# A macaron block (FFN, attention, FFN) on one core: the first two gate and up tiles computed in halves of 256 tokens

**Profiler page.** The page is one execution under the profiler, slowest core; times in us unless marked ns, Lnnn a source line. Parts: engine busy times, 40 slices in busy tenths (PEclk is TensorE's granted clock), DMA queues, the critical chain, the costliest instruction groups (busy, mean ns, idle before and its releaser), DMA issues.

```text
span 485.6 us, 7749 instructions
## 1 busy us (share of the span) xinstructions
PE 467.7 (96%) x2442; PEld 297.7 (61%) x2442; DVE 310.7 (64%) x666; ACT 345.2 (71%) x652; POOL 67.7 (14%) x136
## 2 busy tenths in 40 slices
PE   5999999999999999999899899999999999999993
PEld 3666656565566566556898665655665665655652
DVE  6456668787787866669798955566455655554344
ACT  3798777888778868884667356676668566866674
POOL 4332801400050002121211101000100010000000
PEclk9999999999999999999999999999999999999998
DMA  8992331222023200000000000011000200020002
GB/s 279 358 317 93 111 123 42 68 69 58 22 65 86 59 1 0 1 1 1 1 0 2 2 0 1 0 43 45 1 1 0 86 1 0 0 88 0 2 1 92
DMA packets 22469, 25.75 MB, mean 53 GB/s; under 512 B 2464, under 2 KB 12960, under 8 KB 22432
## 3 DMA queue, kind: packets, MB, share of 16 engines
q1 hardware_dynamic: 22432, 25.30, 16.4%
HBM read 21.10 MB, written 4.19 MB: 52 GB/s over the span
## 4 chain that ended last, share of the span: by engine, by line
PE 87%; DVE 4%; ACT 4%; issue 1%; DMA 1%; SPq 0%; ACTq 0%; DVEq 0%
PE bank L479 64%; PE bank L496 12%; PE bank L559 3%; PE bank L408 3%; PE bank L607 2%; PE bank L387 1%; PE bank L584 1%; DMA stage<-in_L_ffn_w_up_dram 1%; PE bank L597 1%; ACT inter L714 1%; DVE doubled L941 1%; ACT signs L716 1%; ACT t_xhi L672 1%; PE bank L429 1%; DVE stage L1187 0%
## 5 line engine op out<-in xcount | busy, mean ns | idle before, releaser
L950 DVE SCALAR_TENSOR_TENSOR inter<-bank,up_scale,inter 128x512 f32<-128x512 f32 (+1 forms) x86 | 64.6, 751 | 94.0 <-PE bank L479 86.4
L941 DVE SCALAR_TENSOR_TENSOR doubled<-signs,inter 128x512 int16<-128x512 int8 (+1 forms) x116 | 80.6, 695 | 54.6 <-ACT signs L689 27.3
L682 ACT ACTIVATE inter<-bank,silu_scale 128x512 f32<-128x512 f32 (+1 forms) x88 | 60.6, 689 | 66.6 <-PE bank L479 63.4
L479 PE MATMUL bank<-t_xhi,t_wgate 128*128 128x512 f32 (+1 forms) x348 | 103.5, 419 | 0.8 <-ACT t_xhi L672 0.8
L479 PE MATMUL bank<-t_xhi,t_wup 128*128 128x512 f32 (+1 forms) x348 | 98.2, 403 | 0.0
L479 PE MATMUL bank<-t_xlo,t_hgate 128*128 128x512 f16 (+1 forms) x348 | 89.7, 380 | 0.0
L479 PE MATMUL bank<-t_xlo,t_hup 128*128 128x512 f16 (+1 forms) x348 | 89.4, 379 | 0.0
L695 ACT ACTIVATE ints<-doubled 128x512 int8<-128x512 int16 (+1 forms) x116 | 72.6, 626 | 7.8 <-DVE doubled L941 7.7
L479 PEld LDWEIGHTS bank<-t_xhi,t_wgate 128*128 128x128 f32 (+1 forms) x348 | 63.9, 186 | 18.4 <-ACT t_xhi L672 1.1
L479 PEld LDWEIGHTS bank<-t_xhi,t_wup 128*128 128x128 f32 (+1 forms) x348 | 64.5, 185 | 16.7
L689 ACT ACTIVATE signs<-inter 128x512 int8<-128x512 f32 (+1 forms) x86 | 53.2, 619 | 14.1 <-DVE inter L950 13.8
(11 more groups left out here) (102 smaller groups left out, 474.6 us busy)
## 6 DMA issues: line engine op xcount, KB each, us to landing
stage<-in_L_ffn_w_gate_dram SPq DMA_DIRECT2D x20, 256.0 KB, 5.5
stage<-in_L_ffn_w_up_dram SPq DMA_DIRECT2D x20, 256.0 KB, 3.9
stage<-in_L_ffn_w_down_dram SPq DMA_DIRECT2D x20, 256.0 KB, 4.6
out_dram<-x_res SPq DMA_DIRECT2D x15, 256.0 KB, 2.0
x_res<-in_L_attn_x_dram SPq DMA_DIRECT2D x3, 1024.0 KB, 9.3
x_res<-in_L_attn_x_dram SPq DMA_DIRECT2D x4, 256.0 KB, 3.8
stage<-in_L_ffn_w_gate_dram SPq DMA_DIRECT2D x2, 192.0 KB, 5.1
stage<-in_L_ffn_w_up_dram SPq DMA_DIRECT2D x2, 192.0 KB, 4.8
```

The costliest lines, as they stand in the source:

```text
L479: last = nc.tensor.matmul(to[0:isz[i], 0, :], w[:, k, P * i:P * i + isz[i]], m.xt[part][:, k, :], start=(opens and k == 0), stop=(closes a ...
L682: nc.scalar.activation(inter[0:n, i % 2, :], bank[GATE_BANK + i % 2][0:n, 0, :], ACT.Silu, scale=silu_scale[0:n, i:i + 1] if m.ternary els ...
L941: nc.vector.scalar_tensor_tensor(doubled[0:n, p, :], signs[0:n, p, :], -0.5, inter[0:n, p, :], ALU.mult, ALU.add).then_inc(s.doubled, 1)
L950: nc.vector.scalar_tensor_tensor(inter[0:n, i % 2, :], bank[UP_BANK + i % 2][0:n, 0, :], up_scale[0:n, i:i + 1] if m.ternary else 2.0, int ...
```

**Timings so far.**

| | before |
|---|---|
| median of 3 runs | 488.24 us (487.86 to 488.74) |
| the profiled execution: its time, its span | 487.38 us, 485.6 us |
| TensorE busy (matmul) | 467.7 us, 96% |
| ScalarE, VectorE, GpSimd busy | 345.2 us, 310.7 us, 67.7 us |
| share of the chain that ended last: TensorE | 87% |
| DMA queues' share of the span | 16.4% |

**Computes.**

```python
def _L0_ffn_ref(x, w_gate, w_up, w_down):      # w_gate, w_up: 1376 x 512; w_down: 512 x 1376
    xf = x.astype(jnp.float32) / 128.0
    gate = jnp.einsum('bsh,ih->bsi', xf, w_gate)
    up = jnp.einsum('bsh,ih->bsi', xf, w_up)
    inter = jax.nn.silu(gate) * up
    inter_q = jnp.trunc(jnp.clip(inter * 128.0, -128.0, 127.0)).astype(jnp.int8)
    down = jnp.einsum('bsi,hi->bsh', inter_q.astype(jnp.float32), w_down)
    return jnp.trunc(jnp.clip(down * 128.0, -128.0, 127.0)).astype(jnp.int8)

def _L0_attn_ref(x):
    q = jnp.transpose(x, (2, 0, 1))
    scores = jnp.einsum('lnc,lmc->lnm', q, q) / scale
    prob = jax.nn.softmax(scores, axis=-1)
    msg = jnp.einsum('lnm,lmc->lnc', prob, q)
    return x + jnp.transpose(msg, (1, 2, 0))

x = x + 0.5 * _L0_ffn_ref(_layernorm(x, axis=-1), w_gate, w_up, w_down)
x = x + _L0_attn_ref(_layernorm(x, axis=-1))
x = x + 0.5 * _L0_ffn_ref(_layernorm(x, axis=-1), w_gate, w_up, w_down)
```

**Modification.** The loads of x tiles 2 and 3 are issued after the first gate and up weight tiles. Units 0 and 1 of the first block are computed by `first_units`: every sweep is split into tokens 0 to 255 and 256 to 511, and the sweeps of the first half stand ahead of the turning of x tiles 2 and 3. These two tiles are turned into the banks of tiles 0 and 1 (`turn_bank`), and the first four weight tiles use two banks (`prep_bank`). ScalarE, VectorE and GpSimd take up the same order.

```diff
@@ -216,9 +216,14 @@
         def quarters(i):
             return bank[i][:, 0, :].rearrange("p (g k) -> p g k", k=P)
 
+        def turn_bank(m, blk, st):
+
+            at_start = m.ternary and isinstance(blk, int) and blk == 0
+            return quarters(TURN_BANKS[st % 2 if at_start else st])
+
         def prep_bank(m, n):
 
-            b = bank[PREP_BANK + n % 4][:, 0, :]
+            b = bank[PREP_BANK + (n % 2 if m.ternary and n < 4 else n % 4)][:, 0, :]
             return (b.bitcast(BF16)[:, 0:512] if m.ternary else b).rearrange("p (g k) -> p g k", k=P)
 
 
@@ -306,9 +311,12 @@
                 sp.dma_start(stage[:, down_slot + i, :].rearrange("p (c i) -> p c i", c=KC)[:, :, 0:n],
                              down_rows[:, :, P * i:P * i + n]).then_inc(down_landed[i], 16)
 
-            for st in range(ST):
+            for st in range(2):
                 sp.dma_start(x_res[:, st, :], x_tiles[:, st, :]).then_inc(tile_landed[st], 16)
             for i in range(IT):
+                if i == 1:
+                    for st in range(2, ST):
+                        sp.dma_start(x_res[:, st, :], x_tiles[:, st, :]).then_inc(tile_landed[st], 16)
                 n = isz[i]
                 for w, slot in ((w_gate, gate_slot + i), (w_up, up_slot + i)):
                     sp.dma_start(stage[0:n, slot, :], w[P * i:P * i + n, :]).then_inc(gate_up_landed[i], 16)
@@ -374,9 +382,12 @@
                     pe.wait_ge(down_landed[i], 16 * m.loads)
                 else:
                     pe.wait_ge(gate_up_landed[i], 32 * m.loads)
-                at_least(pe, s.weight_ready, n - 3)
-                if m.ternary and n in (2, 3):
-                    pe.wait_ge(s.x_lo, n - 1)
+                if m.ternary and n < 6:
+                    at_least(pe, s.weight_ready, n - 1)
+                elif m.ternary and n < 8:
+                    pe.wait_ge(s.x_lo, n - 3)
+                else:
+                    at_least(pe, s.weight_ready, n - 3)
                 to = prep_bank(m, n)
                 weights, one = (stage_upper, ident_bf16) if m.ternary else (stage, ident)
                 for k in range(KC):
@@ -403,10 +414,65 @@
                     else:
 
                         at_least(pe, s.silu_done if st == 2 else s.inter_done, blk * IT - 1)
-                    to = quarters(TURN_BANKS[st])
+                    to = turn_bank(m, blk, st)
                     for k in range(KC):
                         last = nc.tensor.transpose(to[:, k, :], xn[:, st, P * k:P * k + P], ident[:, :])
                     last.then_inc(s.turned_x, 1)
+
+            def turn_tile_at_start(st):
+
+                pe.wait_ge(s.ln_done, st + 1)
+                at_least(pe, s.x_lo, st - 1)
+                to = turn_bank(m, 0, st)
+                for k in range(KC):
+                    last = nc.tensor.transpose(to[:, k, :], xn[:, st, P * k:P * k + P], ident[:, :])
+                last.then_inc(s.turned_x, 1)
+
+            def half_sweep(which, i, part, c, opens, closes):
+
+                w = m.w_half[which] if part else m.w[which]
+                cols = slice(c * 512 // 2, (c + 1) * 512 // 2)
+                to = bank[(UP_BANK if which else GATE_BANK) + i]
+                for k in range(KC):
+                    last = nc.tensor.matmul(to[:, 0, cols], w[:, k, P * i:P * i + P], m.xt[part][:, k, cols],
+                                            start=(opens and k == 0), stop=(closes and k == KC - 1))
+                if closes:
+                    last.then_inc(s.up_ready if which else s.gate_ready, 1)
+
+            def first_units():
+
+                turn_weights(0)
+                turn_tile_at_start(0)
+                turn_tile_at_start(1)
+                pe.wait_ge(s.x_hi, 2)
+                half_sweep(0, 0, 0, 0, True, False)
+                turn_weights(1)
+                pe.wait_ge(s.weight_ready, 2)
+                half_sweep(1, 0, 0, 0, True, False)
+                pe.wait_ge(s.weight_ready, 3)
+                half_sweep(0, 1, 0, 0, True, False)
+                pe.wait_ge(s.weight_ready, 4)
+                half_sweep(1, 1, 0, 0, True, False)
+                turn_tile_at_start(2)
+                pe.wait_ge(s.x_lo, 2)
+                for which in range(2):
+                    pe.wait_ge(s.half_ready, which + 1)
+                    half_sweep(which, 0, 1, 0, False, False)
+                turn_tile_at_start(3)
+                for which in range(2):
+                    pe.wait_ge(s.half_ready, which + 3)
+                    half_sweep(which, 1, 1, 0, False, False)
+                pe.wait_ge(s.x_hi, ST)
+                half_sweep(0, 0, 0, 1, False, False)
+                half_sweep(1, 0, 0, 1, False, False)
+                turn_weights(2)
+                pe.wait_ge(s.x_lo, ST)
+                half_sweep(0, 0, 1, 1, False, True)
+                half_sweep(1, 0, 1, 1, False, True)
+                turn_weights(3)
+                for which in range(2):
+                    half_sweep(which, 1, 0, 1, False, False)
+                    half_sweep(which, 1, 1, 1, False, True)
 
             def gate_high_of_half(blk, c):
 
@@ -454,8 +520,6 @@
                 hi, lo = 0, 1
                 if not m.ternary:
                     sweeps = [(gate, hi), (up, hi)]
-                elif first and i < 2:
-                    sweeps = [(gate, hi), (up, hi), (gate, lo), (up, lo)]
                 elif first:
                     sweeps = [(gate, hi), (gate, lo), (up, hi), (up, lo)]
                 elif i % 2:
@@ -481,8 +545,6 @@
                             start=(opens and k == 0), stop=(closes and k == KC - 1))
                     if closes:
                         last.then_inc(s.up_ready if which else s.gate_ready, 1)
-                    if first and m.ternary and i == 0 and part == hi:
-                        turn_weights(2 if which else 1)
 
             def down(blk, first):
 
@@ -536,9 +598,9 @@
 
             def ffn_block(f, j, first, last):
                 blk = NB * f + j
-                done = 1 if f and isinstance(j, int) and j == 0 else 0
+                done = 1 if f and isinstance(j, int) and j == 0 else 2 if first and m.ternary else 0
                 for i in range(done, IT):
-                    if first and m.ternary and i:
+                    if first and m.ternary:
                         turn_weights(i + 2)
                     gate_up(blk, i, first)
                 if last:
@@ -622,8 +684,7 @@
             if m.ternary:
                 pe.wait_ge(ident_made, 3)
                 keep_clock(13)
-                turn_weights(0)
-                turn_x(0)
+                first_units()
             else:
                 for i in range(IT + DOWN_LAG):
                     turn_weights(i)
@@ -669,7 +730,7 @@
             def keep_x(blk, st, n=None):
 
                 act.wait_ge(s.turned_x, ST * blk + (st if n is None else n) + 1)
-                nc.scalar.activation(m.xt[0][:, :, P * st:P * st + P], quarters(TURN_BANKS[st]),
+                nc.scalar.activation(m.xt[0][:, :, P * st:P * st + P], turn_bank(m, blk, st),
                                      ACT.Copy, scale=X_SCALE if m.ternary else 1.0).then_inc(s.x_hi, 1)
 
             def silu_of_gate(blk, i):
@@ -847,10 +908,13 @@
                 keep_values(k + 1, 1 - b)
 
             if m.ternary:
-                keep_weights(0)
-                for st in range(ST):
-                    keep_x(0, st)
+                keep_weight(gate_slot)
+                keep_x(0, 0)
+                keep_x(0, 1)
+                keep_weight(up_slot)
                 keep_weights(1)
+                keep_x(0, 2)
+                keep_x(0, 3)
             else:
                 for i in range(IT + DOWN_LAG):
                     keep_weights(i)
@@ -920,7 +984,7 @@
 
                 n = ST * blk + (st if n is None else n)
                 dve.wait_ge(s.x_hi, n + 1)
-                nc.vector.scalar_tensor_tensor(m.xt[1][:, :, P * st:P * st + P], quarters(TURN_BANKS[st]), X_SCALE,
+                nc.vector.scalar_tensor_tensor(m.xt[1][:, :, P * st:P * st + P], turn_bank(m, blk, st), X_SCALE,
                                                m.xt[0][:, :, P * st:P * st + P].bitcast(F32),
                                                ALU.mult, ALU.subtract).then_inc(s.x_lo, 1)
 
@@ -1245,19 +1309,35 @@
                         keep_x_rest(NB, st, n)
                 add_messages(NK - 1, slice(first, B))
 
-            def norm_first():
+            def stats_at_start(st):
+
+                dve.wait_ge(tile_landed[st], 16 * m.loads)
+                ln_stats(0, st, slice(st, st + 1))
+                ln_stats_made(0, 0, st)
+                ln_aggregate(st)
+
+            def apply_at_start(st):
+
+                ln_apply(0, st, slice(st, st + 1))
+
+            if not m.ternary:
                 for st in range(ST):
-                    dve.wait_ge(tile_landed[st], 16 * m.loads)
-                    ln_stats(0, st, slice(st, st + 1))
```

(54 more changed lines are left out.)

**Effect.** Run time stayed within half a per cent, up by 0.42%.

The changed kernel took 489.76 us (median of 9 runs, 488.33 to 491.89) against 488.13 us of the kernel before (9 runs, 487.42 to 489.01): ratio 1.0042, 95% interval 1.0027 to 1.0057. The medians lie 1.63 us apart; the ratio on record, worked out apart from them, stands for about 2.0 us. The median is just above the upper bound of the prediction, 489.7 us. The profiled execution took 489.87 us, with a span of 488.1 us, 2.5 us more than before. The profiled execution of the kernel before took 487.38 us, less than each of its nine timed runs, so the two profiles lie further apart than the medians; the microseconds that follow are those of the two profiles.

What follows compares the result with a forecast made beforehand. TensorE, busy 96% of the span, was taken to bound the kernel; 2.7 us gained at the start, all given back, minus 0.1 to plus 0.4 us at unit 2, gave 488.4 us, 487.2 to 489.7 in 8 of 10 cases.

Steps and rivals of the forecast that it cites:

- An earlier first sweep: Start of the first block: first gate sweep at about 9.1 us instead of 11.81, 2.7 us earlier.
- Splitting a sweep in two costs TensorE almost nothing: Sweeps of units 0 and 1: a 256-column half sweep takes 0.47 us against 1.05 us for a full one.
- The gain is given back at step 4 through ScalarE: Second transpose group of step 4 waits for ScalarE's copy, ending near 21.2 us; unit 2 minus 0.1 to plus 0.4 us.
- almost 2 us: TensorE's wait in step 4, from arriving at about 19.4 us until ScalarE's first copy of step 3 ends near 21.2.

**Why the time rose by 2 us where none was forecast.**

**The main cause.** In the changed kernel TensorE turns the weight tiles of step 2 at 15.84 us instead of 14.32, because ten half sweeps now stand ahead of them, where two full sweeps (as much work as four half ones) stood before. That outweighs the first sweep's earlier start. ScalarE's chain behind them (three copies, the table load, silu, sign, first copy of step 3) keeps its length, and TensorE waits 1.66 us for its end, idle. Unit 2, the third tile of the inner dimension, starts 1.00 us later than before, and then the granted clock falls to 0.50, which makes this unit 1.60 us longer (5.32 against 3.72 us). Together 2.6 us at 28 us of the span, 2.5 us at its end. The medians lie only 1.63 us apart (the ratio stands for 2.0): of 35 further runs of the kernel before, 14 had a lower mean clock too (0.995 or less, against 0.996 or more) and a median time 1.8 us above the others', and its profiled execution was not of that kind. With step 2 turned ahead of four of the half sweeps the kernel took 486.14 us, ratio 0.9985 to the kernel before, where the change as it was gave 1.0042.

**An earlier first sweep: right.** The prediction put the first gate sweep at 9.1 us; it came at 9.45, against 11.81 before. 2.4 of the 2.7 us are there.

**Splitting a sweep in two costs TensorE almost nothing: right, but each half was priced a little low.** The prediction took 0.47 us for a half sweep, read from the starts of weight loads. By the matmul rows two neighbouring half sweeps of the high part took 1.05 us (14.79 to 15.84 us), just what one full sweep takes (11.81 to 12.86 in the kernel before), and a half sweep of the low part 0.44 us. The ten half sweeps ahead of step 2 thus take 4.9 us (six of 0.525, four of 0.44) and not 4.6. With step 2 turned sooner and all half sweeps kept, nothing of the loss was left.

**The gain is given back at step 4 through ScalarE: right, and mis-sized.** The prediction had step 2 turned at 15.2, a chain of 5.45 us on ScalarE from there to the first copy of step 3, and this copy, for which step 4 on TensorE waits, ending near 21.2. The chain took just 5.45 us (15.84 to 21.29), but its start was 0.6 us late: the first half sweep by 0.35 us, and the way from there to step 2 took 6.4 instead of 6.1 us, mostly by the half sweeps. Since TensorE stood at this wait in either case, all 0.6 us went into unit 2. Two small terms had no price: TensorE went on 0.15 us after the copy's end (21.87 to 22.02), and the last group of step 4 waited for the next copy too, so that the eight transposes up to unit 2 took 0.68 us, where eight took 0.43 before (12.86 to 13.29 us). With all of this unit 2 came at +1.00 us, where minus 0.1 to plus 0.4 was forecast.

**What the wait does to the clock: this step was missing, and it made the prediction wrong.** The prediction foresaw that TensorE would stand "almost 2 us", priced only the delay and put nothing for the clock. With seven matmuls that compute nothing of use put into this very wait, unit 2 started at 22.79 us, as late as in the changed kernel (22.70), yet took 3.71 us and not 5.32: the granted clock stayed at 1.00. So the idle time, not the half sweeps or the late start, lowered the clock, for 1.6 us. Each side of this has one trace; the mean clock of the timed runs, 0.995 or less in 8 of 9 without the filling and in 4 of 12 with it, agrees. That idle time of this length always does so is not shown. The Trainium skill, "TensorE: Matmul & The Clock Gate", section "What's actually happening", states that the gate knows two levels, 1.2 and 2.4 GHz; the trace agrees, with 0.50 from 24 to 27 us and 1.00 before 23 and after 28 us.

**ScalarE's table load, part of the chain.** It takes 1.28 us in these traces. The Trainium skill, "ScalarE activation tables: per-element evaluation and per-set limits", section "What a function is on this engine", gives 1283 ns for it, which the trace matches. Loaded at the start in the changed kernel it made TensorE's wait 0.23 instead of 1.66 us, and unit 2 started at 21.43; in the kernel before the same early load was worth nothing (ratio 1.0006, 0.9990 to 1.0023). The median of the changed kernel with the early load, ratio 1.0014, was nonetheless above the 0.998 that was expected and that its trace suggests, and why stays open: the mean clock was 0.995 or less in 8 of its 12 runs, and only the profiled one has a trace. Also open is why the clock falls after 1.66 us of idle time here and not after the 1.74 us that the kernel before waits for its first weights at 8.28 us.

**What is left of an earlier start.** With step 2 turned sooner, unit 2 starts at 21.44 us against 21.70 before: of the 2.4 us at the first sweep hardly anything gets through. The 0.26 us are themselves within what the start varies by: the first weights were turned at 7.22 to 7.62 us in the four traces with the changed order of loads and at 7.74 and 8.28 us in the two with the old one. Counted from there, unit 2 comes after 13.8 us with step 2 sooner, after 13.4 before and after 15.5 in the changed kernel. What holds it back is still ScalarE: step 4 on TensorE, 0.83 us long before, takes 1.35 us behind ScalarE's copies of step 3, which start at 20.04.

**What to carry to other kernels.**

In this kernel an earlier start on the busiest engine was worth only what the second busiest could follow. For such a change, find the first hand-over behind the start, take the chain of the other engine from its own start (here the turning of step 2, not the first sweep), and see whether that start moved forward or back. When a change turns a hidden slack into an idle wait of the matmul engine, price the wait twice, once for itself and once for the clock behind it (here 1.0 and 1.6 us in the trace), and move the work that feeds the other engine ahead of the work that only fills this one.

**What the runs showed of the hardware.**

The granted clock did not fall during the idle 1.66 us (20.4 to 22.0) but about 1.7 us after the work had begun again, at 23.7 us, while TensorE was busy, and it came back at about 27.1 us. A second such fall, at the start of the attention behind waits of 1.1 and 2.0 us, showed in two of six profiled executions (granted clock 0.83 in the 10 us from 230 us), one of them of the kernel before with only the early table load, the other of the changed kernel with the filled wait. The same two waits stand in the other four, the kernel before among them, at a clock of 1.00: such a wait does not by itself settle whether the clock falls.

Executions of the kernel before on one chip differed by up to 3 us (485.89 to 488.93 us). They lie in two groups by their mean granted clock: 486.41 us is the median of the 21 with 0.996 or more, 488.18 us that of the 14 with 0.995 or less. One fall of the kind seen in the traces (3.4 us at 0.50) would make this difference in clock, an estimate; where it lies in those executions was not shown.

Eight 256-column float32r matmuls, each with a new weight tile, took 1.05 us (14.79 to 15.84 us in the changed kernel), 0.13 us each, though the record of one such weight load is 0.188 us long and four of them lie within 0.53 us: their records overlap.
